# The scales of ScalarE's exponentials come from registers instead of a 128x1 tile

### What does this kernel compute?

```python
# first layer, d = 8
scores = jnp.einsum('bhqd,bhkd->bhqk', Q, K) / sqrt(d)
scores = jnp.where(causal, -jnp.inf, scores)
probs = jax.nn.softmax(scores, axis=-1)
heads = jnp.einsum('bhqk,bhkd->bhqd', probs, V)
...
# second layer, dk = 64
v = jnp.einsum('ntc,hdc->nhtd', x, w_v)
a = jnp.einsum('nhtd,nhsd->nhts', q, k) / jnp.sqrt(jnp.asarray(dk, x.dtype))
a = jnp.where(mask[None, None], jnp.asarray(-jnp.inf, a.dtype), a)
a = jax.nn.softmax(a, axis=-1)
y = jnp.einsum('nhts,nhsd->nthd', a, v)
```

### Which lines change?

ScalarE gets three registers. Each is filled once, from one element of the tile that held the scale, ahead of the first use; the exponentials of both layers and the copy of the second layer's values then name the register as their scale instead of the 128x1 tile. The other tile scales (qk_scale, stats) stay. TensorE gets one more wait, on ScalarE's copy of the values of the pair, ahead of the first weighing of each pair.

```diff
--- before.py
+++ after.py
@@ -761,6 +761,8 @@
                     ins = a.activation(at[:, :, :, again], at[:, :, :, first], ACT.Copy)
                 ins.then_inc(dups_done, 1)
 
+            exp_by = [a.alloc_register(f"exp_by_{k}") for k in range(2)]
+            v_by = a.alloc_register("v_by")
             copy_heads(0)
             act.wait_ge(values_set, 1)
             act.wait_ge(first_turned, 2)
@@ -790,6 +792,9 @@
                     copy_whole(n, in_banks(XTH[:, 0] if kind == "xt" and key[0] != 1 else XTF[:]))
                 if kind == "wsplit":
                     act.wait_ge(scale_ready, 2)
+                    if key == 0:
+                        a.load(exp_by[1], exp_scale[1][0:1, 0:1].bitcast(I32))
+                        a.load(v_by, v_back[0:1, 0:1].bitcast(I32))
                     a.activation(wqkv1[:, key, 0], w_raw[key], ACT.Copy,
                                  scale=qk_scale[1][:, key:key + 1]).then_inc(w_high, 1)
                 if kind == "v":
@@ -832,6 +837,7 @@
                     copy_out(n, KT[key % SETS], slot[0].bitcast(F16))
                     if key == 0:
                         copy_heads(1)
+                        a.load(exp_by[0], exp_scale[0][0:1, 0:1].bitcast(I32))
                         act.wait_ge(w_in, 16 * W_LOADS)
                         for k in range(3):
                             if k == 2:
@@ -846,14 +852,14 @@
                     e_no = 2 * CH * key + 2 * arg[0] + arg[1]
                     if e_no >= GROUP_BUFS:
                         act.wait_ge(pv0, (e_no - GROUP_BUFS) // 2 + 1)
-                    copy_whole(n, group_buf[e_no % GROUP_BUFS], ACT.Exp, exp_scale[0][:, 0:1])
+                    copy_whole(n, group_buf[e_no % GROUP_BUFS], ACT.Exp, exp_by[0])
                 if kind == "gheads" and key == G - 1:
                     save_heads(key)
 
                 if kind in ("pq", "pk"):
                     copy_whole(n, in_banks((QH if kind == "pq" else KH)[key % SETS]))
                 if kind == "pv":
-                    copy_whole(n, in_banks(V1s[:, key % SETS]), ACT.Copy, v_back[:, 0:1])
+                    copy_whole(n, in_banks(V1s[:, key % SETS]), ACT.Copy, v_by)
                 if kind == "turn":
                     act.wait_ge(slot_filled, SLOT_NO[n] + 1)
                     a.activation(sht[0][:, key % 2], slot[0][0:2 * T, 0:P], ACT.Copy,
@@ -872,7 +878,7 @@
                             old_p, old_c = divmod(g_no - CHUNK_BUFS, CH - BASE)
                             act.wait_ge(pv1, CH * old_p + old_c + BASE + 1)
                             act.wait_ge(summed, ADDS * old_p + old_c + 1)
-                    copy_whole(n, dst, ACT.Exp, exp_scale[1][:, 0:1])
+                    copy_whole(n, dst, ACT.Exp, exp_by[1])
                 if kind == "sum":
                     if key >= 2:
                         act.wait_ge(sums_in, 16 * (key - 1))
@@ -1219,6 +1225,7 @@
 
                 pe.wait_ge(slot_act, read("A", "exp", p, c))
                 if c == 0:
+                    pe.wait_ge(slot_act, read("A", "pv", p, None))
                     pe.wait_ge(acc1_saved if p else acc0_saved, p or G)
                 if (p, c) == (0, 0):
                     wait_for_banks(AT["weigh", 0, 0])
```

### What does the profiler show before the change?

How to read it: one execution, slowest core, us unless ns; L and a number is a source line. 1 busy time by engine, 2 the same in 40 slices (tenths; PEclk the granted TensorE clock), 3 DMA queues, 4 the chain that set the end, 5 groups by cost and what they waited for, 6 DMA issues and landing times.

```text
span 771.9 us, 21579 instructions
## 1 busy us (share of the span) xinstructions
PE 708.9 (92%) x9387; PEld 421.0 (55%) x9387; DVE 533.9 (69%) x730; ACT 460.9 (60%) x544; POOL 488.1 (63%) x387
## 2 busy tenths in 40 slices
PE   2768988988888899999999999999999999999997
PEld 1533535445444464666555565655785655666764
DVE  7599889888988786777957556774446465653137
ACT  2424877987787879555565654745525656764502
POOL 6824546206853400689898889969649778889640
PEclk9855999999999999999999999999999999999999
DMA  8000000000000000001011001110101100111000
GB/s 280 2 1 2 4 1 3 3 2 3 3 2 3 1 3 2 2 3 31 3 29 29 30 3 30 31 30 3 29 3 29 31 4 28 29 31 43 27 18 28
DMA packets 13225, 16.20 MB, mean 21 GB/s; under 512 B 3052, under 2 KB 10572, under 8 KB 13132
## 3 DMA queue, kind: packets, MB, share of 16 engines
q1 hardware_dynamic: 12556, 14.50, 6.5%
q10 hardware_dynamic: 576, 0.33, 0.1%
HBM read 13.26 MB, written 1.17 MB: 19 GB/s over the span
## 4 chain that ended last, share of the span: by engine, by line
PE 73%; DVE 11%; ACT 8%; issue 3%; POOL 3%; DMA 1%; SPq 0%; ACTq 0%; DVEq 0%; POOLq 0%
PE ps L1284 21%; PE ps L1233 17%; DVE big L1097 7%; ACT Pr L714 6%; PE ps L1204 6%; PE ps L1263 6%; PE ps L1450 6%; PE ps L1489 3%; PE ps L1457 3%; PE ps L1294 2%; PE ps L1399 2%; PE ps L1274 1%; PE ps L1244 1%; PE ps L1407 1%; PE ps L1254 1%
## 5 line engine op out<-in xcount | busy, mean ns | idle before, releaser
L714 ACT ACTIVATE Pr<-ps,exp_scale 128x1024 f32<-128x1024 f32 (+1 forms) x284 | 277.0, 1032 | 111.2 <-PE ps L1284 54.8
L696 POOL TENSOR_TENSOR V0s<-V0s,Pr 128x1024 f32<-128x1024 f32 x77 | 181.4, 2356 | 94.4 <-PE ps L1233 58.7
L1128 DVE TENSOR_REDUCE mxb<-ps 128x8 f32<-128x1024 f32 (+1 forms) x152 | 173.6, 1163 | 95.3 <-PE ps L1284 75.1
L1097 DVE TENSOR_REDUCE big<-ps 128x8 f32<-128x1024 f32 (+1 forms) x159 | 170.6, 1117 | 18.4 <-PE ps L1263 15.7
L1284 PE MATMUL ps<-big 64*128 64x128 f16 (+2 forms) x2560 | 169.2, 260 | 0.7 <-ACT Pr L714 0.4
L1263 PE MATMUL ps<-big 32*128 32x128 f16 (+2 forms) x1280 | 104.7, 275 | 33.9 <-DVE big L1097 16.5
L1284 PEld LDWEIGHTS ps<-big 64*128 64x128 f16 x2560 | 93.3, 94 | 73.7 <-issue 23.6
L1233 PE MATMUL ps<-Pr,V1s 128*64 128x128 f32 (+2 forms) x960 | 110.5, 371 | 0.0
L1263 PEld LDWEIGHTS ps<-big 32*128 32x128 f16 x1280 | 42.9, 94 | 107.8 <-ACT Pr L714 43.9
L696 POOL TENSOR_TENSOR acts<-acts,Pr 128x1024 f32<-128x1024 f32 x35 | 83.2, 2378 | 18.7 <-PE ps L1233 8.4
L1204 PE MATMUL ps<-Pr,V0s 128*18 128x128 f32 (+2 forms) x1280 | 77.8, 368 | 0.2 <-ACT Pr L721 0.2
(11 more groups left out here) (246 smaller groups left out, 911.7 us busy)
## 6 DMA issues: line engine op xcount, KB each, us to landing
rec_b<-scratch_dram SPq DMA_DIRECT2D x30, 256.0 KB, 3.9
X<-in_x_dram SPq DMA_DIRECT2D x2, 256.0 KB, 3.5
big<-in_pick_rows_dram SPq DMA_DIRECT2D x2, 256.0 KB, 3.0
X<-in_x_dram SPq DMA_DIRECT2D x1, 512.0 KB, 5.3
rec_b<-in_w_q_dram SPq DMA_DIRECT2D x1, 512.0 KB, 5.8
XT<-in_w_k_dram SPq DMA_DIRECT2D x1, 512.0 KB, 6.6
XT<-in_w_v_dram SPq DMA_DIRECT2D x1, 512.0 KB, 7.4
wo_s<-in_w_o_dram SPq DMA_DIRECT2D x1, 512.0 KB, 8.0
```

The lines of the kernel that those rows point to most:

```text
L696: g.tensor_tensor(dst, dst, src, ALU.add).then_inc(summed, 1)
L714: ins = a.activation(dst[:, part], src, func, scale=scale)
L1097: ins = v.tensor_reduce(maxima_of(mall[:, r, 2 * u:2 * u + 2][:, part], i), block_view(src, i), AX.X, ALU.max, negate=True)
L1128: ins = v.tensor_reduce(maxima_of(mxb[:, r][:, part], arg), block_view(src, arg), AX.X, ALU.max, negate=True)
```

### How long did it take before?

| what | value |
|---|---|
| time before, median of 3 runs | 776.01 us (773.67 to 776.34) |
| span of the profiled execution | 771.9 us |
| TensorE (PE) busy | 708.9 us, 92% |
| VectorE (DVE) busy | 533.9 us, 69% |
| GpSimd (POOL) busy | 488.1 us, 63% |
| ScalarE (ACT) busy | 460.9 us, 60%, 544 instructions |

### Did it help?

New time over old: 0.9961, so close to no change.

The kernel takes 772.81 us, the median of 12 runs, against 776.19 us for the kernel before, also 12 runs. The ratio is 0.9961, with a 95% interval of 0.9944 to 0.9977, so the kernel is 3.0 us faster (0.0039 of 776.19), within 1.8 to 4.3 us. One of the 12 runs took 1022.26 us at a mean granted TensorE clock of 0.644; it counts in the median of 772.81 us but not in the ratio, and the other eleven lie between 768.39 and 776.55 us with a median of 772.33 us. A second set of 12 runs of the same kernel, timed with the experiments, gave 0.9945 (0.9922 to 0.9967). The two intervals overlap between 0.9944 and 0.9967.

The account below looks back on a forecast made before the run. The prediction took TensorE to bound the second layer, and TensorE, VectorE and ScalarE handing PSUM banks in turn the first. Its sum was 776.0 - 2.8 + 0.2 = 773.4 us, range 768.5 to 778.5 us.

Parts of the forecast that it names:

- A register costs what a constant costs: ScalarE's 128x1024 instructions: a register as scale acts like the constant, so each loses about 0.09 us.
- The second layer gives nothing: From 500 to 640 us TensorE is full, so the second layer's shorter exponentials only become idle time of ScalarE.
- The first layer's sum: From 80 to 330 us: about 38 ScalarE instructions on the chain, 0.09 us each, 3.4 us, of which 2.3 us kept.
- VectorE's maxima would take over: First layer: the maxima, 14.3% of the chain, take over part of ScalarE's waits, so two thirds of 3.4 us stay.
- buffers freed earlier: First layer: a little more gain than 2.3 us, because buffers also come free earlier.
- The loads and the extra wait: Three register loads on ScalarE's queue, well under 1 us of the path, and a TensorE wait already met; 0.2 us added.
- The way to the other side: Naming a register holds each ACTIVATE until the previous ends, some 0.1 us each, about 781 us; slower by over 0.5%: 0.14.

### Why was the prediction right, with one term of its sum too small?

**The main cause.** The kernel is faster because the first layer's exponentials, about 0.09 us shorter each, lie on the path in the stage where TensorE, VectorE and ScalarE hand PSUM banks to each other. With only these exponentials reading a register the kernel took 771.54 us against 776.39 us (0.9944). With every register in place, but a tile of zeros as these exponentials' bias (so that each read one operand from a tile again), their 128x1024 form took 1121 ns again and the kernel 776.62 us against 776.27 us (0.9998).

**A register costs what a constant costs: right.** The forecast took 0.09 us off each 128x1024 instruction, from the gap of tile scale (1117 ns) and constant scale (1021 ns). Measured: 1026 ns for the exponential with its scale in a register, 91 ns less. The Trainium skill, "ScalarE: Activation LUTs", section "What ACT_TABLE_LOAD costs", says that each [128,1] pointer operand adds about 93 ns to an ACTIVATE. The traces agree: 1026, 1117 and 1214 ns with none, one and two such operands.

**The second layer gives nothing: right, as far as the noise lets it be seen.** The forecast read it from TensorE, busy for 139.99 of 140 us from 500 to 640 us. With only the second layer's exponentials and its values on registers, ScalarE worked 13.2 us less and the kernel took 776.01 us against 776.39 us (0.9996, interval 0.9980 to 1.0013).

**The first layer's sum: the share kept was too small.** The forecast took ScalarE's share of the chain from 80 to 330 us (16.8%, 42 us, about 38 instructions), 0.09 us each, 3.4 us, and kept two thirds, 2.3 us, because VectorE's maxima would take over; with 0.5 us more for buffers freed earlier and 0.2 us for loads it came to 2.6 us, or 773.4 us. Measured by the ratios were 3.0 us (0.9961, interval 1.8 to 4.3 us) and 4.3 us (0.9945, interval 2.6 to 6.1 us) in two sets of 12 runs. The first set agrees with the 2.6 us, the second only at its edge, so that 772.81 us fell so near to 773.4 us is in part chance.

The traces tell the size better. In each a TensorE piece of 56 matmuls starts where the second layer takes over, and traces can be paired that stood equally long at the lower TensorE clock ahead of it:

| us at the lower clock | start with a tile operand on the first layer's exponentials | start with none | gain |
|---|---|---|---|
| 47.8 | 322.20 (kernel before) | 318.63 (only these exponentials on a register) | 3.6 us |
| 51.2 and 51.3 | 326.41 (only the second layer and the values on registers) | 320.74 (kernel after) | 5.7 us |
| 54.6 | 325.84 (all registers, bias from a tile of zeros) | 322.67 (kernel after, second trace) | 3.2 us |

(The time at the lower clock is summed over windows of 4 us: at half speed it is twice the missing share of the clock.) Each row is a single pair of traces, but all three lie above the forecast's 2.8 us (2.3 and 0.5). VectorE and TensorE did take the chain over, and ScalarE's share fell to 8.0%, but no third of the gain went with that. The full 3.4 us would have been the better term. The window also left out the exponentials ahead of 80 us, where ScalarE's line holds 8.6% of the chain, 6.9 us, or 0.6 us more by the same reckoning.

**The loads and the extra wait: a cost too small to see.** The forecast set 0.2 us against the gain. The run with two of the three loads and the wait, and without the first layer's register, stayed at 0.9996, with an interval of about 1.3 us to either side; the whole change (0.9945) was no slower than the run with only the first layer's load and the wait (0.9944). Whether the loads cost the 0.2 us or nothing cannot be told from that.

**The way to the other side did not come.** It was that naming a register would hold each ACTIVATE back and cost some 0.1 us each, for about 781 us. Two exponentials in a row with register scale took 1.94 us in the trace after, so the second started 0.92 us after the first and 0.10 us ahead of the first one's end:

```profile
322.12 1.94 ACT L714 ACTIVATE Pr<-ps 128x1024 f32<-128x1024 f32 x2 [0.26 <-PE ps L1291]
```

The same two with their scale in a tile, in the kernel before, took 2.12 us, 1.01 us from one start to the next:

```profile
323.58 2.12 ACT L714 ACTIVATE Pr<-ps,exp_scale 128x1024 f32<-128x1024 f32 x2 [0.26 <-PE ps L1284]
```

So the overlap of 0.10 us stayed, and the 0.09 us came off the pace as well as off the length of each.

**What stays open.** It stays open why a second tile operand cost the first layer 12.9 us (789.32 against 776.39 us) when taking the first away gave 3.0 to 4.9 us. Of the 15.1 us by which the trace with two operands was late when the second layer took over, an estimated 7 to 8 us go with its 13.5 us more at the lower clock; what made the rest, and whether the longer exponentials themselves brought the clock down, was not settled. By what path the same operand on the second layer's exponentials cost 2.7 us (779.05 us) is open too.

### What carries over to other kernels?

A scale that is the same in all partitions and computed once belongs in a register: each use is as cheap as a constant's, here 1026 ns in place of 1117. Read the gain only from the stage where the engine is on the chain (here 4.9 us from one half of the saved work, nothing that shows from the other), and where engines alternate on the chain take the chain's share times the saving; taking a third off for the neighbours was too much here (2.8 us against 3.2 to 5.7 us in the paired traces). And test a saving from both sides: an extra operand of zeros put back costs one short edit, and showed here that the same 0.09 us costs more when added than it gives when removed.

### What did the runs show of the hardware that was not expected?

**Short drops of TensorE's clock go with much of the scatter between runs.** The windows from 176 to 192 us and from 118 to 126 us hold one drop in each trace (columns: window, length, busy of PE, PEld, DVE, ACT, POOL, clock, DMA share, GB/s). The kernel before:

```profile
176.00:184.00 8.00, 7.23 (x139) 4.21 (x141) 7.45 (x10) 7.18 (x9) 3.40 (x2) 1.00 0.02 6
184.00:192.00 8.00, 6.13 (x85) 4.72 (x81) 6.63 (x10) 5.99 (x7) 6.76 (x4) 1.00 0.00 0
118.00:126.00 8.00, 7.16 (x105) 5.05 (x105) 6.94 (x10) 4.62 (x7) 6.31 (x4) 0.79 0.01 3
```

The kernel after:

```profile
176.00:184.00 8.00, 7.29 (x121) 5.25 (x117) 5.78 (x8) 5.24 (x7) 3.50 (x3) 0.69 0.02 4
184.00:192.00 8.00, 6.07 (x83) 4.16 (x78) 6.00 (x8) 6.32 (x7) 4.30 (x2) 0.89 0.00 0
118.00:126.00 8.00, 6.22 (x110) 4.50 (x110) 7.75 (x11) 5.28 (x9) 6.31 (x4) 1.00 0.02 3
```

In a window of 8 us at 0.79 TensorE stood about 3.4 us at the lower level (1.2 in place of 2.4 GHz), since 0.21 of 8 us is twice that long at half speed; the two at 0.69 and 0.89 make 6.7 us by the same reckoning. Ahead of these drops TensorE had gaps while it waited for banks (idle 26 us in all from 80 to 330 us before); from 330 to 740 us, where it has none to speak of, the clock reads 1.00 throughout. Among the 23 runs of the kernel before in the last rounds the time goes with the mean granted clock: 774.18 to 776.21 us for eight runs at 0.969, 776.09 to 778.40 us for eleven at 0.967, 782.09 us for the one at 0.958. The two traces of the kernel after show it in one place: 51.3 and 54.6 us at the lower clock ahead of the piece of 56 matmuls, which starts at 320.74 and 322.67 us. It is not the whole of the scatter: a trace with 51.2 us had this piece at 326.41 us and one with 54.6 us at 325.84 us, both with a tile operand on the first layer's exponentials.

**The loss and the gain are not mirror images.** In the first layer 0.09 us less per exponential gave 4.9 us and 0.09 us more cost 12.9 us, about half of it with the clock; in the second, 0.4 us, which is within the interval, and 2.7 us. This would fit an order of work tuned until the slack on the one side was used up, which no run tested.
